# Vision block in float32: taps summed six at a time in the block ahead, the last expert layers behind the last scores, and queries projected once and copied by DMA

### What is the reference?

```python
x: [4, 64, 64, 64] float32

def block(x):
    h = tokenizer(x)                                   # [4, 4096, 64]
    h = h + attention(layernorm(h))
    return h + moe(layernorm(h))

# tokenizer: nine filter values per pixel, computed from the pixel's channels
y    = relu(batchnorm(einsum('oc,bchw->bohw', conv1_w, x) + conv1_b))      # 16 channels
wdyn = einsum('ok,bkhw->bohw', conv2_w, y) + conv2_b                       # 9 taps
out  = einsum('bckhw,bkhw->bchw', unfold3x3(x), wdyn).reshape(b, h*w, c)

# attention: one head of width 64 over 4096 tokens
Q, K, V = x@Wq + bq, x@Wk + bk, x@Wv + bv
out = softmax(Q @ K.T / 8) @ V

# moe: the best of 32 experts per token, hidden width 16
idx = argmax(x @ router_w.T + router_b)
h   = relu(x @ W1[idx] + b1[idx])
out = relu(h @ W2[idx] + b2[idx])
```

### What does the change do?

- The plan of a usual block n sums six of the nine taps (`sum0`, `sum1`) of block n + 5 in group 10, and the last three (`sum2`, with the layernorm) of block n + 4 in group 4; before, all nine taps of block n + 4 stood in groups 0, 2 and 4. `cc` and `cv` of a pair move to groups 4 and 7, `fin` to 1, `pz` to 2, `yt` to 5 and `lg` to 6. Blocks 1 and 2 have plans of their own, and in the opening `cc` and `cv` of blocks 3 and 4 come before the first scores. The DMA queue stores block 3's filters before it spreads block 1's, and loads filters one block further ahead.
- `hid0` to `hid3`, `o2` and `fin` of block 14 move from block 15 into the last groups, behind the last scores, into other places in PSUM. ScalarE copies one half of the last two `o2`, where VectorE copied it before.
- From block 4 on `g` projects each query column once: each half of the partitions gets its own 256 of the 512 columns of each side, ScalarE copies them in two parts, and two DMAs copy each part to the other half of the partitions.

```diff
--- before.py
+++ after.py
@@ -64,7 +64,10 @@
 
 
 NONE = ("sum", "pow", "aw")
-USUAL, FIRST_TAP, TAP_PLACES, LAST = 0, 1, 6, {"hid1": 7, "hid2": 8, "o2": 9}
+USUAL, FIRST_TAP, TAP_PLACES = 0, 1, 6
+
+AT_THE_END = {f"{name}@{BLOCKS - 2}": k for name, k in (("hid0", 7), ("hid1", 8), ("hid2", 7), ("hid3", 8), ("o2", 9))}
+AT_THE_END |= {f"{name}@{BLOCKS - 1}": k for name, k in (("hid1", 7), ("hid2", 8), ("o2", 9))}
 PLACES = 10
 CHUNK = 3
 CHUNKS = TAPS // CHUNK
@@ -79,11 +82,9 @@
 def opening_groups():
     first = "tap0 tap1 tap2 tap3 tap4 tap5"
     return {
-        -1: [*at(0, "c1 " + first), *at(1, "cc cv"),
-             *at(0, "tap6 tap7 tap8 pow0 aw pow1 pow2 pow3 pow4 pow5 xt g")],
+        -1: [*at(0, "c1 " + first), *at(1, "cc cv"), *at(0, "tap6 tap7 tap8 pow0 aw pow1 pow2"), *at(3, "cc"),
+             *at(0, "pow3 pow4 pow5"), *at(3, "cv"), *at(0, "xt g")],
         0: at(1, "sum0 sum1 sum2"),
-        1: at(3, "cc"),
-        2: at(3, "cv"),
         3: at(1, "xt"),
         4: [*at(1, "g"), *at(2, "sum0 sum1 sum2")],
         7: at(2, "xt"),
@@ -94,37 +95,45 @@
     }
 
 
-def behind(m):
-
-    return {2: at(m - 1, "fin"), 3: at(m, "pz"), 6: at(m, "yt"), 7: at(m, "lg"), 10: at(m, "ot"),
-            11: at(m, "hid0"), 12: at(m, "hid1"), 13: at(m, "hid2"), 14: at(m, "hid3"), 15: at(m, "o2")}
-
-
 def merged(*plans):
     return {g: [f for p in plans for f in p.get(g, [])] for g in range(-1, PAIRS + 1)}
 
 
-def second_groups():
-    i, j = NQ, NQ + 1
-    return merged({0: at(i, "sum0"), 1: at(j, "cv"), 2: at(i, "sum1"), 4: at(i, "sum2")}, behind(0),
-                  {8: [*at(i, "xt"), *at(j, "sum0 sum1")], 9: at(i, "g"), 12: at(j, "sum2"), 16: at(j, "xt")})
+def early_groups(n):
+
+    m, i, j = n - 1, 2 * n + 2, 2 * n + 3
+    usual = {2: at(m, "pz"), 3: at(i, "sum0 sum1"), 5: at(m, "yt"), 6: at(m, "lg"), 7: at(i, "sum2"), 8: at(m, "ot"),
+             9: at(m, "hid0"), 10: at(m, "hid1"), 11: at(i, "xt"), 12: at(i, "g"), 13: at(m, "hid2"),
+             14: at(m, "hid3"), 15: at(m, "o2")}
+    if n == 1:
+        return merged(usual, {3: at(j, "cv"), 12: at(j, "sum0 sum1 sum2"), 16: at(j, "xt")})
+    return merged({0: at(i - 1, "g"), 1: at(m - 1, "fin")}, usual,
+                  {4: at(j, "cc"), 7: at(j, "cv"), 12: at(j, "sum0 sum1")})
 
 
 def usual_groups(n):
-    i, j = n + NQ, n + NQ + 1
-    ahead = {1: at(j, "cc"), 4: at(j, "cv")} if j in PAIRED else {}
-    return merged({0: at(NQ + 1, "g")} if n == 2 else {}, ahead,
-                  {0: at(i, "sum0"), 2: at(i, "sum1"), 4: at(i, "sum2")}, behind(n - 1),
-                  {8: at(i, "xt"), 9: at(i, "g")})
+
+    m, i, j = n - 1, n + NQ, n + NQ + 1
+    pair = {4: at(j, "cc"), 7: at(j, "cv")} if j in PAIRED else {}
+    groups = merged({1: at(m - 1, "fin"), 2: at(m, "pz"), 4: at(i, "sum2"), 5: at(m, "yt"), 6: at(m, "lg")}, pair,
+                    {8: at(i, "xt"), 9: at(i, "g"), 10: [*at(m, "ot"), *at(j, "sum0 sum1")]})
+    if n < BLOCKS - 1:
+        return merged(groups, {11: at(m, "hid0"), 12: at(m, "hid1"), 13: at(m, "hid2"), 14: at(m, "hid3"),
+                               15: at(m, "o2")})
+    return groups
 
 
 def last_groups():
+
     m = BLOCKS - 1
-    return merged(behind(m), {16: at(m, "fin")})
+    return merged({2: at(m, "pz"), 3: at(m - 1, "hid0 hid1 hid2 hid3 o2"), 5: at(m, "yt"), 6: at(m, "lg"),
+                   7: at(m - 1, "fin"), 8: at(m, "ot"), 9: at(m, "hid0 hid1 hid2 hid3"), 15: at(m, "o2"),
+                   16: at(m, "fin")})
 
 
 def whole_plan():
-    return [opening_groups(), second_groups(), *(usual_groups(n) for n in range(2, BLOCKS)), last_groups()]
+    return [opening_groups(), early_groups(1), early_groups(2), *(usual_groups(n) for n in range(3, BLOCKS)),
+            last_groups()]
 
 
 def split(fill):
@@ -146,9 +155,7 @@
                         continue
                     name, i = split(fill)
                     k = FIRST_TAP + int(name[3:]) % TAP_PLACES if name.startswith("tap") else USUAL
-                    if i == BLOCKS - 1:
-
-                        k = LAST.get(name, USUAL)
+                    k = AT_THE_END.get(fill, k)
                     count[k] += 1
                     self.of[fill], self.nth[fill], self.earlier[fill] = k, count[k], held.get(k)
                     held[k] = fill
@@ -253,11 +260,13 @@
         filters_loaded = [sem(f"filters_loaded{k}") for k in range(SLOTS)]
         filters_used = [sem(f"filters_used{k}") for k in range(SLOTS)]
         xn_ready, upper_hidden = sem("xn_ready"), sem("upper_hidden")
+        lower_copied = sem("lower_copied")
         y_ready, onehot_ready = sem("y_ready"), sem("onehot_ready")
         out_stored = [sem("out_stored0"), sem("out_stored1")]
         centred_ready, power_written, power_read = sem("centred_ready"), sem("power_written"), sem("power_read")
         flag_ready, first_scale_ready = sem("flag_ready"), sem("first_scale_ready")
         g_tile_ready = sem("g_tile_ready")
+        g_copied = [sem(f"g_copied{k}") for k in range(GRING)]
         max_scores_ready, max_scores_read = sem("max_scores_ready"), sem("max_scores_read")
         diag_ready, shifted_ready, shifted_copied = sem("diag_ready"), sem("shifted_ready"), sem("shifted_copied")
 
@@ -278,6 +287,13 @@
 
             nth = (i - 1) * CHUNKS + part
             return nth % SLOTS, nth // SLOTS
+
+        def half_of(c):
+            return slice(256 * c, 256 * c + 256)
+
+        def g_copies(i):
+
+            return g_copied[i % GRING], 32 * ((i - NQ) // GRING + 1)
 
         def rows_of(r):
             return slice(64 * r, 64 * r + 64)
@@ -322,6 +338,14 @@
                                      rows.unsqueeze(0).broadcast_to([C, CHUNK, BT * W])
                                      ).then_inc(filters_loaded[slot], 16)
 
+            def copy_queries(i):
+
+                g = f"g@{i}"
+                sp.wait_ge(drained[places.of[g]], places.nth[g])
+                for c in range(2):
+                    part = g_t[:, i % GRING, :, half_of(c)]
+                    sp.dma_start(part[rows_of(1 - c)], part[rows_of(c)]).then_inc(g_copied[i % GRING], 16)
+
             first, taps, rest_of_it = KEPT_AT["b2c"][1], ONCE_AT["w2c"][1], ONCE_AT["wkb"][1]
             sp.dma_start(w[:, 0:first], kept[:, 0:first]).then_inc(kept_first_loaded, 16)
             load_image(0, 0, BT + 2, x_first_loaded)
@@ -332,25 +356,29 @@
             load_image(1, 0, TILES + 2, x_loaded[1])
             sp.dma_start(staged[:, rest_of_it:], once[:, rest_of_it:]).then_inc(once_rest_loaded, 16)
             store_filters(1)
-            spread_filters(1)
             store_filters(3)
-            spread_filters(2)
-            spread_filters(3)
+            for i in range(1, NQ):
+                spread_filters(i)
             for n in range(1, BLOCKS + 2):
                 if n % NQ == 1 and n // NQ + 2 < B:
 
                     sp.wait_ge(xn_ready, NQ * (n // NQ + 1))
                     load_image(n // NQ + 2, 0, TILES + 2, x_loaded[n // NQ % 2])
+                if n > 1:
+                    store_block(n - 2)
                 if n == 1:
                     spread_filters(NQ)
                     store_filters(NQ + 1)
                     spread_filters(NQ + 1)
-                elif n + NQ < BLOCKS:
-                    spread_filters(n + NQ)
-                if n > 1:
-                    store_block(n - 2)
+                    copy_queries(NQ)
+                    spread_filters(NQ + 2)
+                    copy_queries(NQ + 1)
+                elif n + NQ + 1 < BLOCKS:
                     if n + NQ + 1 in PAIRED:
                         store_filters(n + NQ + 1)
+                    spread_filters(n + NQ + 1)
+                if n > 1 and n + NQ < BLOCKS:
+                    copy_queries(n + NQ)
             for k in range(2):
                 sp.wait_ge(out_stored[k], 32 * BLOCKS // 2)
 
@@ -510,8 +538,11 @@
                     wait_drained(f"xt@{i}")
                     for r in range(2):
                         for c in range(2):
-                            last = T.matmul(both[rows_of(c), r, :], a_w[rows_of(r), rows_of(c)],
-                                            keys_t[rows_of(r), par, q * 512:(q + 1) * 512], start=True, stop=True)
+                            cols = slice(0, 512) if i < NQ else half_of(c)
+                            last = T.matmul(both[rows_of(c), r, 0:cols.stop - cols.start],
+                                            a_w[rows_of(r), rows_of(c)],
+                                            keys_t[rows_of(r), par, q * 512 + cols.start:q * 512 + cols.stop],
+                                            start=True, stop=True)
                     last.then_inc(done, 1)
                 elif name == "pz":
                     pe.wait_ge(z_copied, i + 1)
@@ -670,6 +701,8 @@
                 if n % NQ == 0 and 0 < b < B:
                     wait_drained(f"xt@{n + NQ - 1}")
                     wait_drained(f"g@{n + NQ - 1}")
```

(24 more changed lines are left out.)

### Where does the old version spend its time?

One profiled execution on the slowest core, in us unless ns is written; L12 is line 12 of the kernel. 1 busy time (PEld: TensorE's weight loads), 2 busy tenths in 40 slices (PEclk: granted clock), 3 DMA queues, 4 the chain that ended last, 5 costly groups with the idle time before them and its releaser, 6 DMA issues.

```text
span 1201.3 us, 29556 instructions
## 1 busy us (share of the span) xinstructions
PE 1115.2 (93%) x12890; PEld 481.3 (40%) x12890; DVE 490.8 (41%) x1102; ACT 626.6 (52%) x681; POOL 10.4 (1%) x34
## 2 busy tenths in 40 slices
PE   5878999998999999999999999999899999999974
PEld 1323644443454434343444434444344343434332
DVE  6781774518072451806336081542703030311223
ACT  1545555554656455564555556465555646455531
POOL 3000000000000000000000000000000000000000
PEclk9989999999999999999999999999999999999996
DMA  7344331203032120302112030120000000000000
GB/s 195 82 106 91 83 80 37 57 1 89 1 73 57 36 55 2 91 2 63 28 28 65 1 89 2 38 54 19 19 2 11 2 10 2 10 2 10 2 10 10
DMA packets 11892, 48.52 MB, mean 40 GB/s; under 512 B 2462, under 2 KB 2590, under 8 KB 11372
## 3 DMA queue, kind: packets, MB, share of 16 engines
q1 hardware_dynamic: 11756, 46.53, 16.4%
HBM read 41.77 MB, written 4.75 MB: 39 GB/s over the span
## 4 chain that ended last, share of the span: by engine, by line
PE 65%; DVE 23%; DVEq 5%; issue 4%; DMA 2%; ACT 1%; SPq 0%; ACTq 0%
PE z_ps L592 25%; PE scores L582 23%; DVE hres L896 5%; DVEq L821 5%; PE both L550 4%; PE both L565 4%; DVE tap_product L891 2%; PE both L445 2%; DVE tap_product L846 1%; DVE tap_product L844 1%; DVE stat L842 1%; DVE stat L848 1%; DMA filter_ring<-filters 1%; PE both L546 1%; PE both L513 1%
## 5 line engine op out<-in xcount | busy, mean ns | idle before, releaser
L751 ACT ACTIVATE probs<-scores 128x1024 f32<-128x1024 f32 x480 | 465.4, 1021 | 449.2 <-PE scores L582 449.2
L582 PE MATMUL scores<-g_t,keys_t 64*64 64x512 f32 x4096 | 508.2, 591 | 4.8 <-issue 3.3
L592 PE MATMUL z_ps<-probs,keys 64*64 64x512 f32 x4096 | 510.4, 594 | 0.0
L582 PEld LDWEIGHTS scores<-g_t,keys_t 64*64 64x64 f32 x4096 | 183.8, 134 | 270.2 <-issue 257.8
L592 PEld LDWEIGHTS z_ps<-probs,keys 64*64 64x64 f32 x4096 | 173.4, 134 | 217.0 <-issue 187.6
L972 DVE COPY o_sb<-both 128x512 f32<-128x512 f32 x15 | 10.4, 692 | 459.9 <-PE both L565 459.9
L896 DVE TENSOR_TENSOR hres<-hres,tap_product 128x504 f32<-128x504 f32 (+1 forms) x128 | 89.2, 697 | 10.8 <-issue 0.4
L891 DVE SCALAR_TENSOR_TENSOR tap_product<-filter_ring,w,xin 128x504 f32<-128x504 f32 (+1 forms) x120 | 89.0, 742 | 7.0 <-DMA filter_ring<-filters 3.1
L550 PE MATMUL both<-y_t,w 64*64 64x512 f32 x496 | 66.6, 597 | 0.0
L744 ACT ACTIVATE hidden<-both 128x1024 f32<-128x1024 f32 (+1 forms) x62 | 62.6, 1010 | 3.0 <-PE both L550 3.0
L565 PE MATMUL both<-hidden,w 64*64 64x512 f32 x480 | 60.6, 591 | 0.0
(11 more groups left out here) (129 smaller groups left out, 533.1 us busy)
## 6 DMA issues: line engine op xcount, KB each, us to landing
filter_ring<-filters SPq DMA_DIRECT2D x90, 384.0 KB, 5.2
out_dram<-out_sb SPq DMA_DIRECT2D x32, 128.0 KB, 2.4
xin<-x_dram SPq DMA_DIRECT2D x6, 528.0 KB, 7.3
hidden<-once_dram SPq DMA_DIRECT2D x1, 930.0 KB, 13.1
hidden<-once_dram SPq DMA_DIRECT2D x1, 576.0 KB, 4.9
filters<-filters_sb SPq DMA_DIRECT2D x30, 18.0 KB
xin<-x_dram SPq DMA_DIRECT2D x1, 384.0 KB, 6.4
xin<-x_dram SPq DMA_DIRECT2D x1, 368.0 KB, 7.6
```

The source lines that it names most:

```text
L582: last = T.matmul(scores[rows_of(h), c, r * 512:(r + 1) * 512], keys_t[rows_of(r), n // NQ % 2, g * 128 + 64 * h:g * 128 + 64 * h + 64], g ...
L592: last = T.matmul(z_ps[rows_of(c), h, :], keys[rows_of(h), n // NQ % 2, 2 * g + r, :], probs[rows_of(h), (2 * g + c) % RING, r * 512:(r + ...
L751: A.activation(probs[:, unit % RING, :], scores[:, c, :], ACT.Exp, scale=SCALE if n else first_scale[:, 0:1]).then_inc(probs_ready, 1)
```

### How long did it take before?

| | us |
|---|---|
| median of 3 runs (lowest, highest) | 1206.12 (1203.44, 1207.32) |
| profiled execution, its own time | 1203.22 |
| its span | 1201.3 |
| TensorE matmuls busy | 1115.2 (93%) |
| ScalarE busy | 626.6 (52%) |
| VectorE busy | 490.8 (41%) |
| mean granted TensorE clock | 0.985 of full |

### What was expected?

The prediction took TensorE to bound the kernel where the change acts, its idle time being the loss. Stops 26 + 2, projection 5, end 9, opening -2 gave 40 us, so 1166 us, range 1156 to 1180 us.

### Did it help?

New time over old: 0.958, so faster.

| | before | after |
|---|---|---|
| median, us | 1204.78 (4 runs, 1203.16 to 1207.32) | 1154.86 (4 runs, 1152.44 to 1155.33) |
| span of the profiled execution | 1201.3 | 1153.4 |
| TensorE matmuls busy | 1115.2 (93%) | 1108.9 (96%) |
| ScalarE busy | 626.6 | 628.5 |
| VectorE busy | 490.8 | 490.1 |

The kernel is faster: ratio 0.958, 95% interval 0.9556 to 0.9604, 49.9 us.

What follows compares the result with a forecast made beforehand.

Steps and rivals of the forecast that it cites:

- The stops: Between 180 and 880 us, 26 of TensorE's 27.0 us idle go; between 110 and 180 us, about 2 of 5.2.
- Which stops: Nearly all TensorE idle time sits before transposes needing normalised rows: 38.4 us over 15 waits, 8.0 of them the opening's.
- Summing ahead as the reason: Before those transposes VectorE owes only three taps and the layernorm, six being summed a block ahead: 26 us gone.
- The projection: Query projection, 0.86 us of TensorE: half the columns save 0.43 us in each of twelve blocks, 5.2 us.
- The end: Block 14's layers, 7.8 us, fill an 8.76 us wait; 2 us won from the clock, 1 given back: 9 us.
- The opening: First filter load queues behind block 3's filters; block 1's taps start near 38 us instead of 33.00: 2 us lost.
- the faster load: In the opening, block 2's filters no longer wait until 51.90 us to load, giving back most of the loss.
- The rival: Single DMA queue starves VectorE: 5.3 us or more lost in each of 12 blocks, some 1215 us; slower given 0.04.

### Why the direction was right and the forecast gain too small

The forecast was 40 us (1166 us), the kernel gained 49.9 (1154.86 us). The main cause of the gain is that TensorE's stops in blocks 1 to 11 are gone: two in each of blocks 3 to 11, one in block 1 and one in block 2. With the new order alone, projection and end left as they were, the kernel took 1170.82 us, 33.9 us less than before.

**The stops, the step that failed.** The forecast took the recorded idle time of TensorE as the whole cost of its stops: 26 us of the 27.0 between 180 and 880 us, and 2 us before that. By the distances between VectorE's copies of `z_ps`, one at the end of each block, the order alone saved 31.25 us in blocks 2 to 11 and 3.63 us in block 1, 34.9 us against 28. Of these 6.9 us, 4.2 are what the stops of blocks 2 to 11 cost beyond the 27.03 recorded, 1.0 comes from counting only 26 of them, and 1.6 lie in block 1. The 1.6 are no property of the order: block 1's one stop (1.87 us) was followed by work at half speed in the profiled execution of the kernel before, and not in two other runs of the same plan of block 1, which took 1.7 us less for it. The 4.2 us are the step that was mis-sized. The trace shows most of them at the stops. Before the change, TensorE in one block:

```profile
556.61 1.90 PE L582 MATMUL scores<-g_t,keys_t 64*64 64x512 f32 x16
559.97 0.70 PE L521 MATMUL both<-wv_w,z_sb 64*64 64x65 f32 x32 [1.47 <-DVE out_sb L980]
...
576.87 1.90 PE L582 MATMUL scores<-g_t,keys_t 64*64 64x512 f32 x16
580.63 0.69 PE L445 MATMUL both<-w,keys 64*64 64x64 f32 x32 [1.86 <-DVE keys L855]
581.12 1.93 PE L592 MATMUL z_ps<-probs,keys 64*64 64x512 f32 x16
```

Sixteen score matmuls are shown as 1.90 us long, but in an unbroken stream the next work starts 1.72 us after them. So the slots were 558.33 and 578.59, the value projection came 1.64 us late (1.47 recorded) and the transposes 2.04 (1.86 recorded): 0.35 us more than recorded over the two. The transposes after a stop also hold the stream for 0.49 us instead of 0.46. The block distances put the whole difference at 0.42 us a block (31.25 against 27.03 over ten). A fallen clock is not behind it: the granted clock is 1.00 in each stretch of 10 us between 180 and 880 us, and the 16 matmuls after the transposes shown take their usual 1.72 us of stream (581.12 to 582.84). The Trainium skill, "Perfetto Trace Analysis", section "Tensor Engine Instruction (MATMUL, LD_WEIGHTS)", says that the end of a TensorE instruction in a profile is an estimate and not an observed drain. No run here tells an estimated end from a real one; what the trace shows is that the row outlasts the next start, 1.90 us against 1.72.

**Which stops, half right.** The forecast put nearly all the idle time before the transposes of the normalised rows, from a total of 38.4 us over 15 waits, of which it gave 8.0 to the opening. The opening (block 0) held 20.7 us of it in four waits, and block 1 another 1.9. Between 180 and 880 us 15.9 us stood there and 11.2 us before the value projection, which needed `fin` drained while VectorE summed six taps first. The sum was not hurt by this, as the change removes both. They are one debt of VectorE's serial work: from its copy of `z_ps` (549.43) to the end of the normalised rows (580.48) it took 31.05 us before, 1.0 of it idle, and 25.8 us after (799.60 to 825.43), 3.9 of it idle. The 8.1 us of work between them are the six taps. With `fin` drained ahead of three taps the first stop vanished and the second grew from 15.9 to 27.5 us in total, and the kernel took 1211.66 us, 6.9 us more than before, as the work behind the longer stop ran at half speed in seven of ten blocks.

**Summing ahead as the reason, not needed.** The forecast gave the six taps in the block ahead as what ends the stops. They do end them, but so does another plan without them: with all nine taps in their own block behind `pz`, and the transposes in group 11 instead of 8, the kernel before took 1171.05 us, and blocks 2 to 11 gained 31.69 us against 31.25. What counts is that TensorE reaches the transposes after VectorE is done, by 1.4 us in the kernel after and by 3.0 us in that one, in the blocks looked at. Both also drain `fin` ahead of the taps, and neither plan was run without that.

**The projection, right.** 5.2 us were forecast. With the projection back in full the kernel took 1160.92 us, 6.1 us more by the medians and 4.3 us in blocks 1 to 11 of the traces. The copies by DMA land in a median of 4.8 us, and no wait of TensorE on them is in the trace.

**The end, right in size, less so in its parts.** 9 us were forecast: 7.8 for block 14's hidden and output layers, 2 from the clock, less 1 given back. Undoing it cost 9.9 us (1170.82 against 1160.92, both with full projections). Block 15 lost 8.25 us in the trace, the 7.8 and 0.45 more, whose cause stays open. Block 14's `fin` is not the reason: against what the list of changes says, it stood behind the last scores before too (TensorE did it at 1163.35 us, after the last weighing of the values). Behind block 15, 1.7 us were gained. That is not much beyond the noise: the stretch took 36.16 to 37.41 us in four executions with the old end, 35.64 and 34.79 in two with the new one. The clock stayed up for the `y_block` transposes (0.69 us, 1.13 before) but not to the end: the chosen-expert transposes took 1.13 us and the first hidden layer 1.95, as before. About 0.7 us were given back there, as these transposes wait until block 14's `fin` is drained, behind VectorE's `onehot`.

**The opening, not shown either way.** 2 us of loss were forecast. Block 0 ended at 125.44, 125.09 and 124.49 us in three executions with the new opening, and at 123.44, 123.66 and 124.93 in three with the old one: 1.0 us later on the average, within the spread. Block 1's taps did start later, at 36.86 us instead of 33.00, where 38 was forecast. Block 2's started at 56.77 instead of 57.30, so the faster load that was to give most of the loss back gave 0.5 us.

**The rival**, a VectorE starved behind the single DMA queue, came about in part, but cost nothing. The forecast put it at 5.3 us lost in each of 12 blocks, less the other gains, some 1215 us; that did not add up, as twelve times 5.3 less the 40 gives about 1230. In the kernel after VectorE does wait for filters, once in every second block; its waits between 180 and 880 us:

```profile
DVE hres L937 <- DMA filter_ring<-filters: 27.4, 4, 7.1
```

The kernel before has none in that stretch. But these waits stand ahead of the six taps that are summed a block ahead, and after them VectorE had nothing to do for 19.7 us in the block looked at (774 to 794 us). TensorE is idle for 0.3 us between 180 and 880 us.

So of the 9.9 us that the forecast missed, 6.5 lie in blocks 1 to 11 (39.7 us against 33.2 for stops and projection together; the stops are 6.9 over, the projection, with the 4.8 left for it, 0.4 under), 0.9 at the end, 0.3 in blocks 12 to 14, 2.0 between the medians and the profiled executions, and the rest is rounding.

### What carries over to other kernels?

Measure the cost of stops on an engine that sets the pace by the period of the loop against the sum of its stream cadences, not by adding up its recorded idle time; the latter was 14% too small here (27.03 us against 31.25). And compare such a period with a second execution of the same code: block 1 differed by 1.7 us between two. When another engine is late for a fill in a fixed order, count its serial work from the last common event to that fill, and first try to ask for the fill later: transposes three groups later, with `fin` ahead of the taps, gave the same gain as summing taps across blocks. Removing only the first of two stops that share one debt gained nothing here, and lost 6.9 us, with slow work behind the longer stops.

### What did the runs show of the hardware that was not expected?

One stop of TensorE was dearer than two with the same sum. At most two stops a block, none over 2.3 us, left the granted clock at 1.00 throughout (180 to 880 us, 27.1 us of waits); one stop of 2.2 to 3.2 us a block, 27.5 us in all, was followed in seven of ten blocks by work at half speed, 1.66 us lost in the one shown, and the ten blocks took 10.65 us longer. The work in that stretch ran at half the rate (3.38 against 1.72 us), so at 1.2 instead of 2.4 GHz. The length alone does not decide it: a stop of 2.57 us left the clock up and one of 2.20 us was followed by the slow one. Nor is the same code treated alike each time. Block 1 has one stop before its transposes. In the profiled execution of the kernel before the weighing of the values behind it took 3.35 us of the stream (153.69 to 157.04), at a granted clock of 0.59 between 153 and 157 us; in the execution with all nine taps in their own block, where block 1 has the same plan and the same stop, it took 1.72 (155.16 to 156.88):

```profile
153.20 0.71 PE L445 MATMUL both<-w,keys 64*64 64x64 f32 x32 [1.87 <-DVE keys L855]
153.69 3.62 PE L592 MATMUL z_ps<-probs,keys 64*64 64x512 f32 x16
157.04 1.99 PE L582 MATMUL scores<-g_t,keys_t 64*64 64x512 f32 x16
```

```profile
154.68 0.69 PE L446 MATMUL both<-w,keys 64*64 64x64 f32 x32 [1.86 <-DVE keys L856]
155.16 1.93 PE L593 MATMUL z_ps<-probs,keys 64*64 64x512 f32 x16
156.88 1.93 PE L583 MATMUL scores<-g_t,keys_t 64*64 64x512 f32 x16
```

So a stop shorter than 2 us can be followed by the slow clock too. That the many short stops of the kernel before go free is shown for 180 to 880 us of one execution; the other executions have no trace. The Trainium skill, "TensorE: Matmul & The Clock Gate", section "What's actually happening", names these two levels and an engine that was idle as what brings the lower one. The traces agree: where the clock fell in these blocks, it fell behind a stop, and the work there ran at half the rate.
